# KAN coefficients combined on GpSimd and turned inside the mixer's last pair

## What was changed

- The coefficients, the first two groups of mixer_out and the last norm's two columns are loaded in turn 16 of the mixer. The coefficients go into a buffer of the mixer that pair 14 no longer needs, the groups into the place of the table of the step weights, whose last use is past.
- GpSimd combines the coefficients after its last work for the mixer: 12 additions and subtractions and 10 multiplications of 128x128.
- TensorE transposes the 16 matrices in turn 17, in four lots at its chunks 1, 2, 24 and 26, into the PSUM tiles of the two scan inputs. The first lot waits for GpSimd's last multiplication. ScalarE copies them out at chunks 28 and 31.
- The row statistics are finished at the end of the mixer's own block, with the square root's and then the sine's table loaded by hand.
- The separate stage with the coefficients is gone. In kan_route the first two loads are gone, and the first turn's angle comes ahead of the second group's normalisation.

```diff
-def mixer_tables(core, on):
+def mixer_tables(core, on, WT, od):
 
     sb = lambda name, shape, dt=F32: core.sbuf("s_" + name, shape, dt, on=on)
-    return {"taps": sb("w_taps", [P, DIRS, C2, DC, P]), "z": sb("w_z", [P, C2, P]), "out": sb("w_out", [P, C2, P]),
-            "bc": sb("w_bc", [P, DIRS, C2, 2 * BC]), "dt": sb("w_dt", [P, DIRS, C2, C2, P]), "sel": sb("w_sel", [PARTS * BC, NV, P], BF16),
+    return {"taps": WT[:].rearrange("p (d c k) e -> p d c k e", d=DIRS, c=C2), "z": sb("w_z", [P, C2, P]), "out": sb("w_out", [P, C2, P]),
+            "bc": sb("w_bc", [P, DIRS, C2, 2 * BC]), "dt": od[:].rearrange("p n (c k) d -> p n c k d", c=C2), "sel": sb("w_sel", [PARTS * BC, NV, P], BF16),
...
+        K = {n: core.sem("kw_" + n) for n in ("loaded", "combined", "minus2", "ps", "kept", "const", "const_kept", "var", "std")}
+        coef = xc[0][:].rearrange("p d c w -> p (d c w)").rearrange("p (j n) -> p j n", j=2)
+        comb = dt[0][:].rearrange("p d c w -> p (d c w)").rearrange("p (m e) -> p m e", e=P)
+        minus2 = brow[0][:, 0:P]
+        comb_ps = [flat_ps[:].rearrange("p c g t -> p (c g t)") for flat_ps in (dA, bP)]
...
+                        if s == 4 and isinstance(i, int) and i == NP:
+                            sp.wait_ge(S["y_read"], NP - 1)
+                            sp.dma_start(coef, aps["L1_attn_kan_coef"].rearrange("p j i k -> j p (i k)")).then_inc(K["loaded"], 16)
+                            sp.wait_ge(S["dt_read"], DIRS * C2 * NP)
+                            sp.wait_ge(S["out_stored"], 16 * 2)
+                            for n in range(2):
+                                sp.dma_start(od[:, n], OD[n * KT:(n + 1) * KT].rearrange("n p d -> p n d")).then_inc(K["loaded"], 16)
+                            for n, name in enumerate(("g", "b")):
+                                sp.dma_start(ln[:, n:n + 1], aps[f"L1_attn_ln_{name}"].rearrange("(p n) -> p n", n=1)).then_inc(K["loaded"], 16)
...
+                chain = Chain(core, pool, "kw_pool_chain")
+                raw = lambda kind, k: coef[:, kind, :].rearrange("p (i k) -> p i k", k=GRID)[:, :, k - 1]
+                nc.gpsimd.memset(minus2, -2.0).then_inc(K["minus2"], 1)
+                pool.wait_ge(K["loaded"], 16 * 5)
+                for n in range(1, 4):
+                    for m, (factor, terms) in KAN_TERMS.items():
+                        if n < len(terms):
+                            sign, kind, k = terms[n]
+                            first = raw(*terms[0][1:]) if n == 1 else comb[:, m, :]
+                            last = tt(comb[:, m, :], first, raw(kind, k), ALU.add if sign > 0 else ALU.subtract)
+                    chain.step(last)
+                for m, (factor, terms) in KAN_TERMS.items():
+                    if len(terms) == 1:
+                        last = nc.gpsimd.tensor_scalar(comb[:, m, :], raw(*terms[0][1:]), factor, None, ALU.mult)
+                    elif factor != 1.0:
+                        last = nc.gpsimd.tensor_scalar(comb[:, m, :], comb[:, m, :], factor, None, ALU.mult)
+                last.then_inc(K["combined"], 1)
...
+                        if c in (28, 31) and isinstance(i, int) and i == NP + 1:
+                            h = (c - 28) // 3
+                            if h == 0:
+                                nc.scalar.preload_act_table_set(SQRT_TABLE)
+                            act.wait_ge(K["ps"], 2 * h + 2)
+                            for k in range(2):
+                                func(WT[:, 8 * h + 4 * k:8 * h + 4 * k + 4, :].rearrange("p m e -> p (m e)"), comb_ps[h][:, k * 512:(k + 1) * 512], ACT.Copy).then_inc(K["kept"], 1)
...
+                act.wait_ge(K["const"], 1)
+                func(const[:], comb_ps[0][:, 0:D], ACT.Copy).then_inc(K["const_kept"], 1)
+                act.wait_ge(K["var"], 1)
+                func(core.ln_tmp[3][:], core.ln_tmp[2][:], ACT.Sqrt).then_inc(K["std"], 1)
+                nc.scalar.preload_act_table_set(SIN_TABLE)
...
+                mean, dmean, var, std = (a[:] for a in core.ln_tmp)
+                chain, st = Chain(core, dve, "kw_dve_chain"), core.st
+                chain.step(tt(mean, st[:, :, 1], st[:, :, 4], ALU.add))
+                tt(dmean, st[:, :, 1], st[:, :, 4], ALU.subtract)
+                chain.step(tt(var, st[:, :, 2], st[:, :, 5], ALU.add))
+                chain.step(tt(dmean, dmean, dmean, ALU.mult))
+                chain.step(nc.vector.tensor_scalar(dmean, dmean, 0.25, 1e-12, ALU.mult, ALU.add))
+                nc.vector.scalar_tensor_tensor(out=var, in0=var, scalar=1.0 / D, in1=dmean, op0=ALU.mult, op1=ALU.add).then_inc(K["var"], 1)
+                dve.wait_ge(K["std"], 1)
+                chain.step(nc.vector.reciprocal(core.rstd[:], std))
+                chain.step(nc.vector.scalar_tensor_tensor(out=core.nmr[:], in0=mean, scalar=-0.5, in1=core.rstd[:], op0=ALU.mult, op1=ALU.mult))
+                dve.wait_ge(K["const_kept"], 1)
...
+                def turn_coefficients(q):
+
+                    if q == 0:
+                        pe.wait_ge(K["combined"], 1)
+                        pe.wait_ge(S["scanned"], CHUNKS * NP)
+                    for k in range(4):
+                        last = nc.tensor.transpose(comb_ps[q // 2][:, (4 * (q % 2) + k) * P:(4 * (q % 2) + k + 1) * P], comb[:, 4 * q + k, :], core.ident[:])
+                    last.then_inc(K["ps"], 1)
...
+                        if c in (1, 2, 24, 26) and isinstance(i, int) and i == NP + 1:
+                            turn_coefficients((1, 2, 24, 26).index(c))
...
+                pe.wait_ge(K["minus2"], 1)
+                pe.wait_ge(K["kept"], 4)
+                mm(comb_ps[0][:, 0:D], minus2, WT[:, B_EE, :], start=True, stop=True).then_inc(K["const"], 1)
...
-def kan_weights(core, WT, const, coef, s_in):
-
-    nc, aps = core.nc, core.aps
-    tmp = ExitStack()
-    with tmp:
-        comb = core.sbuf("kw_combined", [P, NBASIS, D], on=tmp)
-        minus2 = core.sbuf("kw_minus_two", [P, P], on=tmp)
-        ps = core.psum("kw_ps", [P, NBASIS // 4 + 1, 512], on=tmp)
-        s_comb, s_ps, s_wt, s_const = (core.sem(f"kw_{n}") for n in ("combined", "ps", "kept", "const"))
-        with nc.Block() as block:
-            @block.vector
-            def _(dve):
-                chain = Chain(core, dve, "kw_dve_chain")
-                raw = lambda kind, k: coef[:, kind, :].rearrange("p (i k) -> p i k", k=GRID)[:, :, k - 1]
-                nc.vector.memset(minus2[:], -2.0)
-                dve.wait_ge(s_in, 16)
-                depth = max(len(terms) for _, terms in KAN_TERMS.values())
-                for n in range(depth):
-                    for m, (factor, terms) in KAN_TERMS.items():
-                        if n == 0:
-                            last = nc.vector.tensor_scalar(comb[:, m, :], raw(*terms[0][1:]), factor, None, ALU.mult)
-                        elif n < len(terms):
-                            sign, kind, k = terms[n]
-                            last = nc.vector.scalar_tensor_tensor(out=comb[:, m, :], in0=raw(kind, k), scalar=sign * factor, in1=comb[:, m, :],
-                                                                  op0=ALU.mult, op1=ALU.add)
-                    chain.step(last)
-                nc.vector.tensor_copy(minus2[0:1, 0:1], minus2[0:1, 0:1]).then_inc(s_comb, 1)
-                dve.wait_ge(s_ps, 1)
-                nc.vector.tensor_copy(WT[:].rearrange("p m j -> p (m j)"), ps[:, 0:NBASIS // 4, :].rearrange("p m j -> p (m j)")).then_inc(s_wt, 1)
-                dve.wait_ge(s_const, 1)
-                chain.step(nc.vector.tensor_copy(const[:], ps[:, NBASIS // 4, 0:D]))
-
-            @block.tensor
-            def _(pe):
-                pe.wait_ge(s_comb, 1)
-                for m in range(NBASIS):
-                    last = nc.tensor.transpose(ps[:, m // 4, (m % 4) * P:(m % 4 + 1) * P], comb[:, m, :], core.ident[:])
-                last.then_inc(s_ps, 1)
-                pe.wait_ge(s_wt, 1)
-                nc.tensor.matmul(ps[:, NBASIS // 4, 0:D], minus2[:], WT[:, B_EE, :], start=True, stop=True).then_inc(s_const, 1)
...
-                for n, name in enumerate(("g", "b")):
-                    sp.dma_start(ln[:, n:n + 1], aps[f"L1_attn_ln_{name}"].rearrange("(p n) -> p n", n=1)).then_inc(S["ln_loaded"], 16)
                 for i in range(NG + 3):
-                    if live(i):
-                        at(sp, S["xn_ready"], i - 1)
-                        sp.dma_start(od[i % 2][:], OD[i * KT:(i + 1) * KT].rearrange("n p d -> p n d")).then_inc(S[f"od_loaded{i % 2}"], 16)
+                    if 2 <= i < NG:
+                        sp.wait_ge(S["xn_ready"], i - 1)
+                        sp.dma_start(od[:, i % 2], OD[i * KT:(i + 1) * KT].rearrange("n p d -> p n d")).then_inc(S[f"od_loaded{i % 2}"], 16)
...
-                dve.wait_ge(S["ln_loaded"], 32)
...
                 normed(0)
+                turns(0)
                 normed(1)
-                turns(0)
```

(47 more changed lines are left out.)

## The program it belongs to

```python
def _fourier_kan(v, coef):
    vf = v.reshape(-1, shp[-1])
    k = jnp.arange(1, GRID + 1, dtype=v.dtype)          # GRID = 8
    arg = vf[:, :, None] * k
    y = jnp.einsum('nik,jik->nj', jnp.cos(arg), coef[0]) + jnp.einsum('nik,jik->nj', jnp.sin(arg), coef[1])
    return y.reshape(shp[:-1] + (coef.shape[1],))
out = _layernorm(x, ln1_g, ln1_b)
out_f = _mamba(out, ...)
out_b = _mamba(out[:, ::-1], ...)[:, ::-1]
out = _layernorm(out_f + out_b, ln_g, ln_b)
out = _fourier_kan(out, kan_coef)
return out + x
```

## The kernel as it stood

| what | us |
|---|---|
| time, median of 3 runs | 3504.08 |
| the profiled execution's own time | 3522.14 |
| its span in the trace | 3520.3 |
| last row statistics of the mixer end | 3130.5 |
| first tile is normalised in kan_route | 3158.2 |
| first products of kan_route begin | 3169.0 |
| granted TensorE clock, 3123 to 3137 / 3137 to 3165 / 3190 to 3240 | 0.70 / 0.50 / 1.00 |

### Profiler output for the unedited kernel

One profiled execution on the slowest core, in us unless ns is written; L12 is line 12 of the kernel. 1 busy time (PEld: TensorE's weight loads), 2 busy tenths in 40 slices (PEclk: granted clock), 3 DMA queues, 4 the chain that ended last, 5 costly groups with the idle time before them and its releaser, 6 DMA issues. The chain is left out here.

```text
span 3520.3 us, 56028 instructions
## 1 busy us (share of the span) xinstructions
PE 2719.5 (77%) x18635; PEld 2086.9 (59%) x18635; DVE 2575.9 (73%) x3474; ACT 2232.3 (63%) x3991; POOL 2114.0 (60%) x1427
## 2 busy tenths in 40 slices
PE   3999999322999920688888888888888887749994
PEld 2555555221999920256666666666666665639993
DVE  3788887443333357089999999999989999967893
ACT  1577776320222200498899898889989989746652
POOL 1233332464333312389998899898989989832565
PEclk6799999555999965799999999999999999879995
DMA  4455554212666654012222222222222222212222
GB/s 105 91 102 100 106 100 79 73 55 85 192 191 192 193 151 102 31 62 73 82 76 79 75 76 72 79 80 75 78 74 77 73 77 82 84 54 76 67 61 75
DMA packets 221906, 321.69 MB, mean 91 GB/s; under 512 B 37706, under 2 KB 133478, under 8 KB 216874
## 3 DMA queue, kind: packets, MB, share of 16 engines
q1 hardware_dynamic: 200322, 298.46, 30.6%
q0 software_dynamic: 12224, 18.29, 1.5%
q10 hardware_dynamic: 9072, 1.27, 0.3%
HBM read 269.84 MB, written 55.68 MB: 92 GB/s over the span
## 5 line engine op out<-in xcount | busy, mean ns | idle before, releaser
L1720 POOL TENSOR_TENSOR resid_x<-s_ux,s_B_rows 128x1024 f32<-128x1024 f32 x256 | 605.4, 2365 | 141.9 <-PE s_y L2080 141.3
L2000 DVE TENSOR_TENSOR_SCAN resid_x<-s_dA,resid_x 128x1024 f32<-128x1024 f32 x256 | 581.1, 2270 | 126.7 <-ACT s_dA L1811 123.4
L2008 DVE TENSOR_TENSOR_SCAN resid_x<-s_back_decay,s_back_in 128x1024 f32<-128x1024 f32 x256 | 583.4, 2279 | 55.5 <-ACT s_back_decay L1821 55.5
L2080 PE MATMUL s_y<-identity,resid_x 128*128 128x128 f32 x4096 | 553.9, 280 | 7.2 <-issue 6.4
L2080 PEld LDWEIGHTS s_y<-identity,resid_x 128*128 128x128 f32 x4096 | 493.8, 145 | 58.4 <-issue 36.0
L1728 POOL TENSOR_TENSOR resid_x<-resid_x,s_C_rows 128x1024 f32<-128x1024 f32 x192 | 454.5, 2367 | 4.0 <-DVE resid_x L2000 4.0
L2067 PE MATMUL s_back_in<-identity,resid_x 128*128 128x128 f32 x2048 | 293.1, 290 | 141.5 <-ACT resid_x L1832 74.1
L491 DVE TENSOR_REDUCE a_row_max<-a_maxscores 128x2 f32<-128x512 f32 x512 | 335.9, 684 | 87.9 <-PE a_maxscores L566 87.3
L2015 DVE TENSOR_TENSOR resid_x<-resid_x,s_C 128x1024 f32<-128x1024 f32 x320 | 382.3, 1195 | 14.0 <-PE s_C L2057 10.6
L1811 ACT ACTIVATE s_dA<-s_dt,s_A 128x510 f32<-128x510 f32 x512 | 330.0, 676 | 87.7 <-DVE resid_x L2000 87.5
L1832 ACT ACTIVATE resid_x<-s_uT,s_bT 128x256 f32<-128x256 f32 x864 | 368.8, 498 | 1.3
(11 more groups left out here) (391 smaller groups left out, 5349.2 us busy)
## 6 DMA issues: line engine op xcount, KB each, us to landing
s_B_rows<-forward_rows SPq DMA_DIRECT2D x256, 256.0 KB, 3.1
e_w<-L_ffn_w_by_expert SPq DMA_DIRECT2D x71, 768.0 KB, 4.8
s_C_rows<-forward_rows SPq DMA_DIRECT2D x192, 256.0 KB
a_Q<-split_qk SPq DMA_DIRECT2D x96, 192.0 KB
split_qk<-a_parts SPq DMA_DIRECT2D x32, 384.0 KB, 2.7
e_x<-slot_inputs SPq DMA_DIRECT2D x71, 130.0 KB
a_K<-split_qk SPq DMA_DIRECT2D x64, 128.0 KB
c_y<-choice_outputs SPq DMA_DIRECT2D x16, 512.0 KB, 6.7
```

Of the source, the lines that this page charges most:

```text
L1720: tt(R[s, 0], ux[par][:], brow[s % BRING][:].unsqueeze(1).broadcast_to([P, C2, W]), ALU.mult).then_inc(S["in_ready"], 1)
L2000: nc.vector.tensor_tensor_scan(r, a, r, 0.0, ALU.mult, ALU.add).then_inc(S["scanned"], 1)
L2008: nc.vector.tensor_tensor_scan(r[:, ::-1], a[:, ::-1], b[:, ::-1], 0.0, ALU.mult, ALU.add).then_inc(S["scanned"], 1)
L2080: last = mm(YP[:, t, c2 * P:(c2 + 1) * P], R[s, d][:, c2, t * P:(t + 1) * P], core.ident[:], is_transpose=True, start=((s, d) == (0, 1) an ...
```

## Measured

Change in run time: -0.46%.

The changed kernel takes 3480.70 us (median of 20 runs, 3468.19 to 3499.01). The kernel before, measured again beside it, takes 3493.92 us (median of 20, among them the three that the forecast started from; 3488.34 to 3508.31). The ratio is 0.9954 with a 95% interval of 0.9937 to 0.9971, so the change takes off about 16 us, between 10 and 22. Single runs of either kernel lie in two groups some 15 us apart: the lower ones average 3490.7 before (12 runs) and 3471.9 after (10), the upper ones 3505.3 (8) and, but for one run at 3499.01, 3487.8 (9), so that like groups are 18.9 and 17.5 us apart.

A forecast was written before the change was run, and what follows sets the result against it. The prediction took the kernel, where the change acts, to be bound by a serial 27.7 us stretch between two busy stages; about 6 us stay, about 22 go, added work costs 0 to 1: 3504 less 22 is 3482 us, range 3472 to 3493.

The forecast's parts named there:

- the stretch from the last row statistics to the first normalised tile: Mixer's last statistics (3130.51 us) to kan_route's first normalised tile (3158.20): 27.7 us, about 6 staying, about 22 going.
- The store, the barriers and what is not hidden of the statistics: Staying after the mixer: last store and barriers 4.1 us; statistics at most 3.5, about 2 beside the store's landing.
- the start of the last stage: Start of kan_route, no longer waiting for a load: estimated at 0.6 us that stays.
- all of this lies on the path to the end: All 27.7 us count towards the end, since kan_route is paced by TensorE from its first group on.
- the added work would fit into the mixer's end: Mixer's end: coefficients ready at about 3120.3, eight transposes before y's turning at 3122.85, eight in later waits; cost 0 to 1 us.
- a line through its 128x512 and 128x256 operations: GpSimd's combination: from 1.281 and 0.723 us, an estimate of 0.45 us at 128x128, 9.9 us for 22 operations.
- Two readings beside it: Mixer's end: coefficients ready at about 3120.3 after GpSimd's product at 3110.12; TensorE idle then until 3122.85.
- the chance for more than 0.5%: Whole kernel: faster by over 0.5% was given 0.68, within 0.5% 0.29, slower by over 0.5% 0.03.
- The forecast's way to no gain: TensorE's in-order queue waits for GpSimd: at 1.5 us per strided operation, last projection waits over 20 us; time about 3506 us.

## Afterwards

### Why the prediction came out as it did

The main cause of the outcome: the serial coefficient stage (load, combination, transposes, copies) left the path between the mixer and the last stage. With that stage alone put back the time was that of the kernel before (ratio 1.0007, 0.9986 to 1.0028); with that stage alone moved it was 0.9955 of it (0.9936 to 0.9974), the same as the whole change, 0.9954.

- The forecast said that the stretch from the last row statistics to the first normalised tile, 27.7 us in which one engine at a time works, would shrink to about 6. It did, to 6.12 us, but as a sum whose parts were off both ways. The store, the barriers and what is not hidden of the statistics were put at about 5.6 us and took 4.84; the start of the last stage was put at 0.6 and took 1.28. Of that, 1.18 us are VectorE's scaling of the norm's two columns, which took 0.17 in the kernel before. It took 1.18 in all four kernels that load the columns in the mixer and 0.17 in the three that load them in the last stage; why was not looked into.
- It said that all of this lies on the path to the end. It does: the group that follows is paced as before (the first products start 10.66 us behind the first tile, 10.77 before), and nothing shows as given back later. The stretch from the first products to the end was 351.33 us before and 347.06 to 348.40 in all six kernels with the change or a part of it; the long one is before's own profile, whose last experts' matmuls ran at the lower clock (median 421 ns each, 273 after).
- The step that failed is that the added work would fit into the mixer's end, GpSimd being ready 10 us after its last product, before y is turned back, so that all of it would cost 0 to 1 us. The term was mis-sized: I drew a line through its 128x512 and 128x256 operations and took 0.45 us for 128x128. The additions took 0.44 to 0.70 us, the multiplications with a strided input 0.64 and those without 0.52. The 22 took 12.3 us (3101.89 to 3114.15), not 9.9. TensorE waited 2.21 us for them before the turning of y, the granted clock was 0.89 and then 0.83, the next eight transposes took 1.97 us instead of 1.04, and y was turned back 2.3 us late. With the combination left out that end was 2.66 us shorter, so that is what the late combination costs. Two readings beside it were off without effect. GpSimd's last product ended at 3110.12 in the kernel before, and 9.9 us more make 3120.0, not the 3120.3 that was written. And TensorE was not idle from there on until it turned y back at 3122.85, but only for the last 1.74 us, which still hold eight transposes of 1.04 us in all.
- Against the kernel before, only 0.74 us of the 2.7 are seen, which was not forecast: without the wait this part would have been 1.9 us shorter than before. Of these, 0.7 lie between the last scan and the gating, where the granted clock was 1.00 and not 0.72 as in the kernel before; that differs between executions of kernels with the change too (0.72 in the one with the early row loads put back). The other 1.2 lie behind the gating, where the projection took 2.05 us and not 3.43. Before, TensorE was idle between the turnings of y and the granted clock was 0.77 from 3123 to 3130.5; the added transposes fill these gaps. All five kernels that turn the coefficients there projected in 2.05 us, whatever the clock had been before; the two that do not took 3.43 and 3.46. The timeline and the windows (busy time of each engine, granted clock, DMA share, GB/s) of the kernel before:

```profile
3125.54 3.43 PE L2179 MATMUL s_prep<-s_w_out,s_y_gated_T 128*128 128x128 f32 x16 [0.69 <-ACT s_y_gated_T L1892]
```
```profile
3123.00:3130.50 7.50, 4.60 (x24) 3.93 (x23) 1.43 (x7) 1.79 (x3) 0.00 (x0) 0.77 0.12 35
```

- So the stretch from the last scan to the first products gained 20.9 us where 22 were forecast, and the time about 16 (10 to 22). The 20.9 lie inside that interval, and nothing here shows where the rest of them would have gone. That the forecast time of 3482 us lies within 2 us of the measured 3480.7 owes something to chance: it was counted from 3504.08, the median of three runs, where 20 runs give 3493.92. The gain was forecast some 6 us too large by the ratio, and the chance for more than 0.5% was set too high: 0.46% was measured.
- The forecast's way to no gain was that TensorE's queue, in order, would wait over 20 us for GpSimd, each operation taking 1.5 us. The wait came, at a tenth of the size: 2.2 us, the operations taking 0.44 to 0.70.

The two smaller moves, the statistics and the early loads of rows (with the first angle ahead of the second normalisation), are worth less in the kernel before than here. The statistics ran beside the coefficients' load there, so with only these two moved (that is, with the stage put back in the changed kernel) the stretch from the last scan to the first products was 56.2 us, 1.8 less than before. With the stage gone they are worth 4.9 (42.04 against 37.12). And GpSimd was a slow place for the work, but a cheap one: VectorE did the combination's 28 operations in 6.9 us in the kernel before (3139.47 to 3146.33), GpSimd's 22 took 12.3, of which all but 2.7 cost the kernel nothing. The two groups on VectorE, from the timeline of the kernel before:

```profile
3139.47 3.02 DVE L2277 TENSOR_SCALAR kw_combined<-kw_coef 128x128 f32<-128x128 f32 x16 [0.65 <-DMA kw_coef<-L_attn_kan_coef]
3142.52 3.81 DVE L2280 SCALAR_TENSOR_TENSOR kw_combined<-kw_coef,kw_combined 128x128 f32<-128x128 f32 x12
```

The Trainium skill, "GPSIMD Engine Reference", section "Engine selection", has GpSimd at about half VectorE's speed with two inputs and near line rate with one. The trace does not agree for one input at 128x128: 0.52 us, or 0.64 with a strided input, against 0.27 for VectorE on the same strided input, and the measurement decides. With two inputs, one of them strided, it was 0.52 us against VectorE's 0.37, 1.4 times.

### What to carry to other kernels

A stage in which every engine waits for the one before it can be worth its full length once its inputs are ready early, however small each instruction is (here 19.1 us of the stretch for a stage of 19.3, the other moves being in place, and 16.0 without them): look for it between two busy stages, and count from the last thing that really must precede the next stage. Work that ran beside the removed stage becomes exposed, so price each part of a change with the others in place, not alone. When moved work feeds an in-order queue, leave room for the slower engine, or place it behind what the path needs, which no run here tried. Take the slower engine's small operations from rows of that size, not from a line through larger ones.

### What the runs showed of the hardware that was not expected

- A GpSimd operation of 128x128 has a cost that a line through larger ones misses. The groups of GpSimd at the end of the changed kernel's mixer (count, busy us, mean ns, idle before):

```profile
L1830 POOL TENSOR_SCALAR s_dt<-s_xc 128x128 f32<-128x128 f32 x8 | 5.0, 644 | 0.1
L1826 POOL TENSOR_TENSOR s_dt<-s_xc 128x128 f32<-128x128 f32 x8 | 4.0, 566 | 0.0
...
L1826 POOL TENSOR_TENSOR s_dt<-s_dt,s_xc 128x128 f32<-128x128 f32 x4 | 2.0, 522 | 0.2
L1832 POOL TENSOR_SCALAR s_dt<-s_dt 128x128 f32<-128x128 f32 x2 | 1.0, 518 | 0.0
```

  A multiplication by a constant is no cheaper than an addition of two tensors, and a strided input (every eighth element) adds 0.13 us to it.
- Small matmuls put into an engine's gaps can pay for themselves by the clock. With transposes of the coefficients ahead of, between and behind the two turnings of y, the 16 matmuls of the projection that follows took 2.05 us in five kernels, and 3.43 and 3.46 in the two without them. With the combination left out, so that nothing waits, the part from the last scan to the last statistics took 17.68 us, against 19.60 before, although it holds 16 transposes more; 1.2 of the 1.9 us lie behind the gating, where the projection stands.
- Far upstream, where no kernel here differs, the same work varies by tens of microseconds between executions. From the last row maximum of the attention to the first weight load of the first experts it took 262.5 us in the profiled execution of before (604.9 to 867.4), 243.4 in that of the changed kernel, and 233.3 to 234.6 in the five others. These differences are of the size of the spread between single runs. Of the 32.5 us between the profiled executions of the two kernels, 11.5 lie ahead of the first scan. What sets it was not looked into.
